# A graph layer with routed experts: how the node tiles are dispatched to the experts, and the order of the first stage

**Profile.** One profiled execution on the slowest core, in us unless ns is written; L12 is line 12 of the kernel. 1 busy time (PEld: TensorE's weight loads), 2 busy tenths in 40 slices (PEclk: granted clock), 3 DMA queues, 4 the chain that ended last, 5 costly groups with the idle time before them and its releaser, 6 DMA issues.

```text
span 1014.2 us, 19439 instructions
## 1 busy us (share of the span) xinstructions
PE 838.1 (83%) x4834; PEld 722.9 (71%) x4835; DVE 507.6 (50%) x1798; ACT 323.0 (32%) x744; POOL 555.5 (55%) x586
## 2 busy tenths in 40 slices
PE   4887899877787877668999999994269999999994
PEld 2444677666576666547888888883269898999994
DVE  4674344687878787865455444443212223222221
ACT  2443222244442434223222222222023333434341
POOL 4453777777777676677777777765311212112221
PEclk9999999999988888988999999997579999999998
DMA  8877643333434243264666666665124342524221
GB/s 285 357 322 299 212 119 107 106 104 103 132 104 125 90 128 91 96 261 137 193 193 198 191 223 224 213 197 172 71 53 119 96 138 57 177 37 120 37 37 21
DMA packets 57491, 150.75 MB, mean 149 GB/s; under 512 B 11495, under 2 KB 34535, under 8 KB 49416
## 3 DMA queue, kind: packets, MB, share of 16 engines
q0 software_dynamic: 29120, 65.45, 24.8%
q1 hardware_dynamic: 22336, 44.64, 12.4%
q10 hardware_dynamic: 5960, 39.80, 10.2%
HBM read 105.70 MB, written 44.15 MB: 148 GB/s over the span
## 4 chain that ended last, share of the span: by engine, by line
PE 52%; DVE 17%; issue 9%; POOL 6%; DVEq 5%; DMA 5%; ACTq 2%; ACT 1%; SPq 1%; POOLq 0%
PE banks L1076 16%; PE banks L1068 16%; PE banks L869 8%; PE banks L827 4%; POOL ys L530 3%; DVE oh L1289 3%; PE banks L894 2%; DVE scratch L1357 2%; DVE scratch L1383 2%; POOL expert_rows L510 2%; DMA ln2b<-in_vecs 1%; DVEq L1275 1%; DMA out<-scratch,toki 1%; DVEq L1282 1%; PE banks L1055 1%
## 5 line engine op out<-in xcount | busy, mean ns | idle before, releaser
L530 POOL DMA_INDIRECT ys<-rel_messages,idx x392 | 376.1, 960 | 140.0 <-issue 128.0
L750 ACT ACTIVATE ys<-banks,eb1T 128x128 f32<-128x128 f32 x432 | 155.4, 367 | 348.0 <-PE banks L1068 323.4
L869 PE MATMUL banks<-ys,oh 128*128 128x256 f32 x784 | 204.7, 408 | 40.9 <-DVE oh L1289 40.9
L869 PEld LDWEIGHTS banks<-ys,oh 128*128 128x128 f32 x784 | 152.5, 203 | 72.8 <-issue 53.0
L580 POOL DMA_INDIRECT out<-scratch,toki x34 | 52.7, 1549 | 210.7 <-DVEq L1748 210.7
L1289 DVE TENSOR_SCALAR oh<-iota,dstf,ew 128x128 f32 x392 | 110.9, 363 | 36.9 <-DVE wsel L1629 12.1
L1068 PE MATMUL banks<-ys,xnT 128*128 128x128 f32 x896 | 111.0, 283 | 7.7 <-ACT ys L750 6.4
L1068 PEld LDWEIGHTS banks<-ys,xnT 128*128 128x128 f32 x896 | 108.1, 198 | 10.6 <-ACT ys L750 7.7
L1068 PE MATMUL banks<-ys,xn 128*128 128x128 f32 x832 | 100.0, 277 | 6.3 <-ACT ys L750 6.3
L1068 PEld LDWEIGHTS banks<-ys,xn 128*128 128x128 f32 x832 | 96.9, 192 | 8.7 <-ACT ys L750 7.8
L1076 PE MATMUL banks<-xnT,ys 128*128 128x256 f32 x448 | 101.6, 380 | 0.0
(11 more groups left out here) (218 smaller groups left out, 938.2 us busy)
## 6 DMA issues: line engine op xcount, KB each, us to landing
rel_messages<-ys SPq DMA_DIRECT2D x24, 1024.0 KB, 4.5
xnT<-in_ew ACTq DMA_DIRECT2D x18, 1024.0 KB, 6.5
xn<-in_ew ACTq DMA_DIRECT2D x18, 1024.0 KB, 7.3
ys<-expert_rows SPq DMA_DIRECT2D x56, 132.0 KB, 2.5
ys<-rel_messages,idx POOLq DMA_INDIRECT x392
out<-acc SPq DMA_DIRECT2D x5, 640.0 KB, 3.6
acc<-in_x SPq DMA_DIRECT2D x1, 1280.0 KB, 14.9
expert_rows<-padrows SPq DMA_DIRECT2D x9, 132.0 KB, 1.8
```

Source lines behind the costliest of these rows:

```text
L530: pool.indirect_dma_start(out=ring[:, q % SL, j, :], out_offset=None, in_=y_dram[:, :], in_offset=bass.IndirectOffsetOnAxis(ap=idx[:, c:c ...
L750: act.activation(h[:, m, :], up_banks[m % UB][:, m // UB * P:m // UB * P + P], ACT.Gelu, bias=eb1T[:, bass.ds(e, 1), m:m + 1].rearrange("p ...
L869: mm = pe.matmul(banks[:, bass.ds(p % 2, 1), 0:C], oh[:, k % 2, j, :], ring[:, slot, j, :] if isinstance(slot, int) else ring[:, bass.ds(s ...
```

**Old kernel.**

| what | value |
|---|---|
| median of three runs | 1016.36 us (1013.79 to 1020.42) |
| the profiled execution | 1015.92 us, span 1014.2 us |
| TensorE (PE) busy | 838.1 us, 83% |
| GpSimd (POOL) busy | 555.5 us, 55% |
| VectorE (DVE) busy | 507.6 us, 50% |
| ScalarE (ACT) busy | 323.0 us, 32% |
| HBM traffic | 148 GB/s over the span |

**Computes.**

```python
xn = layernorm(x)                                   # x: 3125 x 256
x = x + rgcn(xn, weight, src, dst, rel, edge_w)     # 50000 edges sorted by dst, 8 relations
      + mix(xn)                                     # linear attention, layernorms, a small MLP
xf = layernorm(x)
logits = xf @ Wg + bg                               # 8 experts
top_w, top_i = top_k(logits, 2); top_w = softmax(top_w)
for e in range(8):                                  # hidden width 1024
    out += w_dense[:, e] * (gelu(xf @ W1[e] + b1[e]) @ W2[e] + b2[e])
x = x + out
# dst is drawn as int(3125 * u**2): low node numbers have many more edges
```

**Patch.** A dispatch is now (first tile, tiles, place). The fifth one takes tiles 1 to 4 at early step 11, and only tile 0 is left for the late loop, which handles one tile per pass.

```diff
-DISPATCH = ((4, 5), (3, 8), (2, 10), (1, None))
+DISPATCH = ((20, 5, 5), (15, 5, 8), (10, 5, 10), (5, 5, 0), (1, 4, 11))
+ROUND_D = 3
```

GpSimd sends the fourth and fifth dispatch between its last additions of early results, instead of the fourth behind them:

```diff
-            for n in range((NG - EARLY - LEAD) // BLK, STEPS - 1):
+            for k, n in enumerate(range((NG - EARLY - LEAD) // BLK, STEPS - 1)):
+                scatter(ROUND_D + k)
                 add(n)
-
-            scatter(LAST_D)
```

In the late loop the inverse root comes from ScalarE (Sqrt) and VectorE (reciprocal) instead of GpSimd (pow), with buffers of its own for the row and the slots:

```diff
-            with pool.Fori(0, pool.snap(cnt, min_val=1, max_val=NT // LG)) as k:
-                pool.wait_ge(var_ready, k + (EARLY_D + 1))
-                pool.tensor_tensor(rs3, var3, minus_half[:, :], ALU.pow).then_inc(rs_ready, 1)
+            with pool.Fori(0, pool.snap(cnt, min_val=1, max_val=NT)) as k:
                 pool.wait_ge(slots_ready, k + (EARLY_D + 1))
...
+            act.activation(table_use[:, :], eps[:, :], ACT.Sqrt)
             act.load(cnt, latei[0:1, 0:1])
...
+                act.activation(rs3[:, 0:1], var3[:, 0:1], ACT.Sqrt).then_inc(dev3, 1)
...
+                act.activation(row, row, ACT.Copy, scale=rs3[:, 0:1]).then_inc(rows_ready, 1)
+                act.activation(table_use[:, :], eps[:, :], ACT.Gelu)
```

On VectorE the result of the last early step moves behind the counts, and TensorE waits for it before the expert loop. SyncE loads the eight counts at once:

```diff
+            filled = [sp.alloc_register(f"sp_filled{e}") for e in range(X)]
+            sp.load(filled, counti[0:1, 0:X])
             for e in range(X):
-                n = sp.value_load(counti[0:1, e:e + 1], min_val=0, max_val=NP)
+                n = sp.snap(filled[e], min_val=0, max_val=NP)
                 sp.dma_start(slot_dram[bass.ds(n + e * CAP, P), :], padrows[:, :]).then_inc(pads_sent, 16)
```

In the first stage the message matmuls of a tile are cut in two halves (by c), with the transposes of the next tile between them, and ScalarE issues the loads of the edge arrays behind tile 4 instead of behind tile 0's transposed copy:

```diff
             turn0(0)
             for t in range(NT):
-                message(t)
+                message(t, 0)
                 if t + 1 < NT:
                     turn0(t + 1)
+                message(t, 1)
...
             for t in range(NT):
                 if t + 1 < NT:
                     turned_kept(t + 1)
                 message(t)
+                if t == EDGES_BEHIND:
+                    act.dma_start(dstrow, a["dstrow"].rearrange("(p k) e -> p k e", k=RK)).then_inc(edges_loaded, 16)
+                    for dst, name in ((src3[:, 0, :], "srcT"), (src3[:, 1, :], "relT"), (src3[:, 2, :], "dstT"),
+                                      (ew[:, :], "ewT")):
+                        act.dma_start(dst, a[name]).then_inc(edges_loaded, 16)
```

More of the change, by code:

```diff
@@ L42 @@
 KEYS_AHEAD = 2
+EDGES_BEHIND = 4
 LAST_ROWS = 64
@@ L59 @@
 RK = 2
-DISPATCH = ((4, 5), (3, 8), (2, 10), (1, None))
+DISPATCH = ((20, 5, 5), (15, 5, 8), (10, 5, 10), (5, 5, 0), (1, 4, 11))
+ROUND_D = 3
 EARLY_D = len(DISPATCH)
-LAST_D = EARLY_D - 1
+SENT = [sum(n for _, n, _ in DISPATCH[:d]) for d in range(EARLY_D + 1)]
+PARTS = [sum((n + 1) // 2 for _, n, _ in DISPATCH[:d]) for d in range(EARLY_D + 1)]
 SCRATCH = 6800
@@ L249, in build @@
         xfT_after = after.take(LG * C).rearrange("p (j c n) -> p j c n", j=LG, c=CC)
+        rows_late = after.take(ROW).rearrange("p (j c) -> p j c", j=1)
+        sloti_late = after.take(2).bitcast(I32).rearrange("p (c j) -> p c j", c=2)
         meta = sb("meta", [P, 2, ROW - C])
@@ L420, in _ @@
                 load_tile(sp.value_load(steprow[0:1, n // VT, n % VT:n % VT + 1], min_val=0, max_val=PAD_ROW), n, 0)
-                if n == 1:
-                    store_group(LAST_D)
+                for d in range(ROUND_D, EARLY_D):
+                    if n == DISPATCH[d][2] + 1:
+                        store_group(d)
             load_tile(PAD_ROW, STEPS, 0)
@@ L508, in scatter @@
                 for c in range(2):
-                    for j in range(LG):
+                    for j in range(DISPATCH[d][1]):
                         pool.indirect_dma_start(
@@ L557, in _ @@
                 for c in range(2):
[L558 to L563, removed]
+                    pool.indirect_dma_start(
+                        out=slot_dram[:, :],
+                        out_offset=bass.IndirectOffsetOnAxis(ap=sloti_late[:, c, :], axis=0),
+                        in_=rows_late[:, 0, :], in_offset=None).then_inc(rows_sent, 16)
+                pool.wait_ge(rows_sent, k * 32 + 16 * 2 * (SENT[EARLY_D] + 1))
                 alone(pool)
@@ L669, in hidden, with scale_rows, turned @@
                        .then_inc(h_ready, 1)
-            def scale_rows(d, b=None):
+            def scale_rows(d):
                 act.wait_ge(rs_ready, d + 1)
                 act.wait_ge(rows_centered, d + 1)
-                for j in range(LG):
-                    row = rows[:, d % 2 if b is None else b, j, 0:C]
+                for j in range(DISPATCH[d][1]):
+                    row = rows[:, d % 2, j, 0:C]
                     act.activation(row, row, ACT.Copy, scale=rs3[:, j:j + 1]).then_inc(rows_ready, 1)
[L678 to L682, removed]
+            def turned(d, k, to=xfT):
+                n = min(2, DISPATCH[d][1] - 2 * k)
+                act.wait_ge(rows_turned, PARTS[d] + (k + 1))
+                act.activation(to[:, 2 * k:2 * k + n].rearrange("p j c n -> p (j c n)"), turn_bank[:, 0:n * C],
                                ACT.Copy).then_inc(rowsT_ready, 1)
@@ L709, in _ @@
             for i in range(ROUNDS + 2):
-                stage = [i - r if r is not None else None for _, r in DISPATCH]
+                stage = [i - r for _, _, r in DISPATCH[:ROUND_D]]
                 if i == ROUNDS + 1:
@@ L714, in _ @@
                     early_weights(1)
-                for d in range(LAST_D):
+                for d in range(ROUND_D):
                     if stage[d] == 1:
@@ L759, in _ @@
                 gelus(e, n, 0)
[L760 to L768, removed]
+                for d in range(ROUND_D, EARLY_D):
+                    at = n - DISPATCH[d][2]
+                    if at == 1:
+                        scale_rows(d)
+                    if at == 2:
+                        turned(d, 0, to=xfT_after)
+                        turned(d, 1, to=xfT_after)
+                    if at == 3 and DISPATCH[d][1] > 4:
+                        turned(d, 2, to=xfT_after)
+                    if at == 4:
+                        halved(d)
                 if n % VT == VT - 1:
@@ L818, in turn0, with message @@
                 last.then_inc(xn_turned, 1)
[L820 to L830, removed]
+            def message(t, c):
+                if c == 0:
+                    pe.wait_ge(xT_kept, t + 1)
+                    if t >= 2:
+                        pe.wait_ge(y1_kept, t - 1)
+                for b in range(KB):
+                    k = slice(b * HD, (b + 1) * HD)
+                    mm = pe.matmul(yset[t % 2][:, b, c * C:(c + 1) * C], xnT[k, t, c, :], wblk[k, c, :, k],
+                                   start=True, stop=True)
+                    if c == CC - 1 and b % 2:
+                        mm.then_inc((y0_made, y1_made)[b // 2], 1)
             turn0(0)
             for t in range(NT):
-                message(t)
+                message(t, 0)
                 if t + 1 < NT:
                     turn0(t + 1)
+                message(t, 1)
             pe.wait_ge(keys_loaded, 32)
@@ L943, in mix_y, with rows_turn @@
                 last.then_inc(y_made, 1)
[L946 to L950, removed]
+            def rows_turn(d, k):
+                if k:
+                    pe.wait_ge(rowsT_ready, PARTS[d] + k)
+                for j in range(2 * k, min(2 * k + 2, DISPATCH[d][1])):
+                    pe.wait_ge(rows_ready, SENT[d] + (j + 1))
                     for c in range(CC):
                         o = (j % 2 * CC + c) * P
-                        last = pe.transpose(bank[:, o:o + P],
-                                            rows[:, d % 2 if b is None else b, j, c * P:(c + 1) * P], ident[:, :])
+                        last = pe.transpose(turn_bank[:, o:o + P], rows[:, d % 2, j, c * P:(c + 1) * P], ident[:, :])
                 last.then_inc(rows_turned, 1)
             def gate(d, of=xfT):
-                pe.wait_ge(rowsT_ready, 3 * d + 3)
-                for j in range(LG):
+                pe.wait_ge(rowsT_ready, PARTS[d + 1])
+                for j in range(DISPATCH[d][1]):
                     for c in range(CC):
@@ L963, in gate, with ranks @@
                 last.then_inc(logits_made, 1)
+            def ranks(bank, n):
+                pe.matmul(bank[:, 0:n * X], upper[:, :], both[:, 0:n, :].rearrange("p j e -> p (j e)"), start=True, stop=False)
+                pe.matmul(bank[:, 0:n * X], ones[:, :], before[:, LG - n:LG, :].rearrange("p j e -> p (j e)"),
+                          start=False, stop=True).then_inc(rank_made, 1)
             def rank(d, bank=turn_bank, with_total=False):
@@ L968, in rank @@
                     total(bank)
-                pe.matmul(bank[:, 0:LG * X], upper[:, :], both.rearrange("p j e -> p (j e)"), start=True, stop=False)
-                pe.matmul(bank[:, 0:LG * X], ones[:, :], before[:, 0:LG, :].rearrange("p j e -> p (j e)"),
-                          start=False, stop=True).then_inc(rank_made, 1)
+                ranks(bank, DISPATCH[d][1])
             def total(bank):
```

(119 more changed lines are left out.)

135 lines of the change are left out of this document (69 added, 66 removed).

**After the run.** New time over old: 0.9893, so faster.

| | before | after |
|---|---|---|
| median | 1015.5 us | 1004.93 us (1003.8 to 1006.45) |
| ratio | | 0.9893, 95% interval 0.9874 to 0.9911 |
| span of the profiled execution | 1014.2 us | 1003.0 us |
| TensorE / VectorE / ScalarE / GpSimd busy | 838 / 508 / 323 / 556 us | 837 / 513 / 330 / 558 us |

The change gains 1.1%, about 11 us, where 26 were forecast; the range of 981 to 1000 us doesn't hold the time.

What follows compares the result with a forecast made beforehand. TensorE was taken to set the first stage's pace and be close to full in the early steps, with GpSimd's scatters delaying the last dispatch; 1016.4 - 6.5 - 2.5 - 21.5 + 4 = 990 us, 981 to 1000 in 8 of 10 cases.

Steps and rivals of the forecast that it cites:

- I charge 4 us: Early steps: four moved tiles' gate matmuls, transposes and ranks add about 7 us on TensorE, partly hidden by GpSimd's gathers; 4 us charged.
- with half of the matmuls behind the transposes that wait is covered: First stage: TensorE's 0.46 us wait per tile for ScalarE's copy of the transposed tile goes; 9 us, taken as 6.5 us.
- The reservation that the DMA engines would be full: First stage: DMA engines, already 0.87 busy, would all be needed for the same bytes in 2.73 instead of 3.19 us per tile.
- The edge arrays loaded only behind tile 4: Start: ln2b's load holds GpSimd and the first tiles until 19.33 us; about 1 MB less of edge arrays saves some 2.5 us.
- The late part: Last early step to expert loop: one tile, ScalarE's root, counts loaded once; expert matmuls from about 722 us, saving 21.5 us.

**Why the prediction was wrong.**

- The main cause of the measured outcome. The part between the early expert steps and the loop over the remaining expert tiles shrank by 20.9 us (49.84 to 28.95 us), where only one node tile is dispatched now; the stretch of early steps that took up the other four tiles grew by 15.3 us (136.19 to 151.49 us) and gave most of that back. Of the 15.3 us, 10.9 come from two waits (6.3 of them TensorE's standing, 4.7 its matmuls at a lower granted clock behind the waits) and 4.4 are left without them: with the inverse root placed earlier among GpSimd's gathers and the wait for the store of the four tiles one edge group later, the same stretch took 140.55 us and the kernel 995.5 us instead of 1004.93.
- "I charge 4 us" for the dispatch of four tiles moved into the early steps: the sum counted TensorE's matmuls, transposes and ranks, and without the two waits the stretch was indeed only 4.4 us longer, 3.3 of them more busy time of TensorE. The step that failed is that it counted nothing else. The dispatch also brings a store that VectorE's next addition waits for, and an inverse root on GpSimd that ScalarE waits for ahead of a step's gelus. GpSimd issues gathers in program order, and the root stood behind seven groups of them; it came at 617.28 us, and ScalarE had waited 9.99 us. With only the root moved, to behind three groups, the kernel took 999.87 us. With the store wait moved alone it took 1003.52 us, as TensorE then stood 6.69 instead of 3.99 us at the root.
- The first stage's message matmuls cut in two halves around the next tile's transposes, forecast at 6.5 us with "with half of the matmuls behind the transposes that wait is covered": the wait of 0.46 us a tile was covered, and 0.09 us a tile came of it (3.18 to 3.09 us). The step missed the next hand-over: with the halves cut by c, the half of the channels, all four PSUM banks of a tile are complete only in the second half, ScalarE copies two of them in 1.09 us, and the transposes two tiles on write into the first of these. With the transposes waiting for the first copy alone, a tile took 2.64 us at the same matmul durations, the first gather came at 90.33 us instead of 98.56 and the kernel took 998.04 us. Not all of that is shown to be the hand-over's: later in that execution the sixteen matmul records of a tile took 1.29 us instead of 2.09, and what shortened them is open. The reservation that the DMA engines would be full was not what bound the changed kernel (share 0.88, 358 GB/s); it binds once the hand-over is gone (1.02, 403 GB/s). The Trainium skill, page "TensorEngine Tiling (Array Packing)", section PSUM Bottleneck, warns that once tiling has sped TensorE up, the copies out of PSUM may become the limit; this trace agrees, with 1.09 us of copies in a chain of 3.09.
- The edge arrays loaded only behind tile 4, forecast at 2.5 us: the load that GpSimd starts on (ln2b) landed 3.5 us earlier, but issuing the loads held ScalarE for nearly 4 us at tile 4, and TensorE with it for 2.43. With the loads put back the first gather came 1.55 us later (100.11 us). Together with the halves the stage gave 1.0 us, not 9.
- The late part, forecast at 21.5 us, gave 20.9. The terms in the traces: the gate 1.00 us instead of 4.43, padding stores issued in 4.10 us instead of 9.20, two of GpSimd's scatters at its end instead of ten. No run takes these apart. The prediction read the padding stores as the last thing ahead of the expert loop; the chain ran over the ten scatters (the last landed at 738.35 us, the issue of the padding stores was over at 737.30), so both had to shrink. The root on ScalarE brought two table loads of 1.28 us each that the forecast didn't have; that the total came out so near is in part luck. The expert matmuls start at 732.73 us, and not at 722, mostly because the early steps end 9.9 us later.
- Sum: with 1.0 instead of 9 from the first stage and 15.3 instead of 4 in the early steps, 19.3 us of the forecast gain are missing, and 0.6 in the late part. 4.4 us came back between the first gather and the early steps; this stretch took 381.70 us in the trace of the changed kernel, 386.10 in that of the kernel before and 382.3 to 385.0 in those of its six variants, so that its share in the gain stays open.

**What to carry to other kernels.**

When work is moved into a stretch that is full, cost its waits in every in-order queue that it passes, not only its matmuls: here a root of 1.2 us behind seven groups of gathers cost the two steps around it 7.2 us (30.81 us instead of 23.64 with the root placed earlier), more than the 3.3 us of added TensorE work. Removing one hand-over of a double-buffered loop uncovers the next, so write down the whole cycle of each buffer (made, copied, written again) before pricing the gap. When an experiment frees one of two waits in a row, look at the visits one by one: the total can stay still while the first wait is gone.

**What the runs showed of the hardware.**

- The order of 32-row matmuls matters: in turn over four row groups and four PSUM banks sixteen records take 2.09 us, in turn over two and two 2.62 us, both with transposes of 0.69 us beside them. Which of the two counts, groups or banks, no run shows.
- The same sixteen records take 2.09 us in some executions and stretches and 1.26 us in others, and the transposes 0.69 and 0.41 us: the two levels of 1.2 and 2.4 GHz are the likely reading, which no run proves. In the kernel with the store wait moved, whose first stage is that of the changed kernel, five tiles ran at the faster durations, 2.32 us each, and the first gather came at 94.78 us instead of 98.56. The timeline of that stretch:

```profile
37.82 0.41 PE L835 MATMUL banks<-ident,xn 128*128 128x128 f32 x2 [0.72 <-ACT ys L616]
...
38.16 1.26 PE L845 MATMUL banks<-scratch,xnT 32*128 32x256 f32 x16
...
40.14 0.41 PE L835 MATMUL banks<-ident,xn 128*128 128x128 f32 x2 [0.72 <-ACT ys L616]
```

- The granted clock of the profile doesn't tell the two apart in this stage: it reads 1.00 for 56 to 87 us of the changed kernel, at 2.09 us, and 0.50 for 66 to 84 us of the kernel with the store wait moved, at the same durations. The kernel whose halves were cut by bank had TensorE busy in 34.0 of the 34.0 us from 56 to 90 us, and still the slower durations. By the Trainium skill, page "TensorE: Matmul & The Clock Gate", Part 1, the clock's recorded events on this chip have been "observed to be unreliable"; the two windows agree with it. In the early steps the two do go together: behind the late root a block of twenty records took 4.64 us at a granted clock of 0.50 and 2.50 us at 1.00.
- Stores of 1 MB each, beside loads, reached 421 GB/s from 53 to 60 us of the kernel whose transposes wait for one bank, at a DMA share of 1.02.
